# Other PSUM places for the score and maximum tiles around an attention head, and a later first maximum

**Trace summary.** One profiled execution on the slowest core, in us unless ns is written; L12 is line 12 of the kernel. 1 busy time (PEld: TensorE's weight loads), 2 busy tenths in 40 slices (PEclk: granted clock), 3 DMA queues, 4 the chain that ended last, 5 costly groups with the idle time before them and its releaser, 6 DMA issues.

```text
span 963.4 us, 19327 instructions
## 1 busy us (share of the span) xinstructions
PE 925.1 (96%) x8056; PEld 679.9 (71%) x8056; DVE 702.7 (73%) x1467; ACT 400.1 (42%) x515; POOL 239.8 (25%) x351
## 2 busy tenths in 40 slices
PE   6499999999999999999999999999999999999997
PEld 5377788875567778885547878887555777888643
DVE  5679777757778877756787887766667887774763
ACT  3252477532043357743015337764202434774100
POOL 3610444310101244430010234441001123443000
PEclk9699999999999999999999999999999999999999
DMA  9490000020319000030038400003020900002000
GB/s 262 128 2 1 1 3 2 21 70 1 110 22 2 1 2 3 3 89 1 1 110 24 1 1 2 3 2 89 1 87 19 6 1 1 3 2 68 23 1 22
DMA packets 51225, 28.69 MB, mean 30 GB/s; under 512 B 35137, under 2 KB 47810, under 8 KB 50498
## 3 DMA queue, kind: packets, MB, share of 16 engines
q1 hardware_dynamic: 50994, 27.06, 24.3%
q10 hardware_dynamic: 144, 0.39, 0.2%
HBM read 22.99 MB, written 4.33 MB: 28 GB/s over the span
## 4 chain that ended last, share of the span: by engine, by line
PE 89%; DVE 4%; issue 2%; ACT 2%; POOL 1%; DMA 0%; SPq 0%; DVEq 0%; ACTq 0%; POOLq 0%
PE PS L1218 23%; PE PS L1120 15%; PE PS L1139 15%; PE PS L1087 8%; PE PS L1158 5%; PE PS L1160 5%; PE PS L1159 5%; PE PS L1060 5%; PE PS L964 4%; DVE v_sb L811 3%; ACT p_sb L606 1%; PE PS L981 1%; POOL v_lo L407 1%; PE PS L996 1%; PE PS L1006 1%
## 5 line engine op out<-in xcount | busy, mean ns | idle before, releaser
L786 DVE CUSTOM_DVE_ANT_0 PS<-PS,causal_row 128x640 f32<-128x640 f32 (+7 forms) x256 | 192.4, 774 | 81.8 <-PE PS L1087 81.4
L1218 PE MATMUL PS<-qk,o_w 128*128 128x512 f32 x512 | 226.8, 594 | 0.2 <-DVE o_sb L831 0.2
L606 ACT ACTIVATE p_sb<-PS 128x768 f32<-128x768 f32 (+7 forms) x256 | 155.7, 649 | 158.2 <-PE PS L1120 157.7
L1218 PEld LDWEIGHTS PS<-qk,o_w 128*128 128x128 f32 x512 | 94.5, 190 | 107.1 <-issue 103.3
L811 DVE COPY_PREDICATED v_sb<-p_sb,PS 128x512 f32<-128x512 uint32 x224 | 152.9, 739 | 18.2 <-PE PS L1160 15.4
L1139 PE MATMUL PS<-v_sb,p_sb 128*64 128x65 f32 x4608 | 156.6, 224 | 0.0
L1139 PEld LDWEIGHTS PS<-v_sb,p_sb 128*64 128x64 f32 x4608 | 142.7, 138 | 18.4 <-issue 11.9
L427 POOL TENSOR_SCALAR_AFFINE_SELECT p_sb<-p_sb 128x128 f32<-128x128 f32 x256 | 91.4, 368 | 202.5 <-ACT p_sb L606 200.6
L1120 PE MATMUL PS<-q_hl,k_hh 128*128 128x512 f32 (+3 forms) x384 | 119.0, 364 | 6.9 <-ACT p_sb L606 3.6
L874 DVE SCALAR_TENSOR_TENSOR qk<-k_hh,qk 128x1024 f32<-128x1024 f32 x96 | 113.7, 1221 | 12.7 <-PE PS L1218 7.4
L1087 PE MATMUL PS<-k_hh,q_hl 128*128 128x512 f32 (+3 forms) x384 | 105.9, 360 | 3.3 <-issue 3.3
(11 more groups left out here) (140 smaller groups left out, 968.1 us busy)
## 6 DMA issues: line engine op xcount, KB each, us to landing
k_hh<-sel_rows SPq DMA_DIRECT2D x24, 256.0 KB, 5.1
v_lo<-v_lower SPq DMA_DIRECT2D x3, 2048.0 KB, 8.0
x_sb<-x SPq DMA_DIRECT2D x4, 512.0 KB, 4.9
qk<-v_exp SPq DMA_DIRECT2D x1, 2048.0 KB, 9.4
o_w<-o_exp SPq DMA_DIRECT2D x4, 512.0 KB, 13.5
v_lower<-v_lo SPq DMA_DIRECT2D x1, 2048.0 KB, 6.3
q_hl<-sel_rows SPq DMA_DIRECT2D x8, 256.0 KB, 3.9
out<-v_sb SPq DMA_DIRECT2D x4, 512.0 KB, 3.3
```

What stands on the lines that cost most here:

```text
L606: nc.scalar.activation(p_sb[:, h % 2, P_AT[j]:P_AT[j + 1]], src, ACT.Exp, scale=SCALE).then_inc(prob_ready, 1)
L786: v.tensor_tensor_reduce(keys_of, keys_of, causal_row[:, N - 128 * (t + 1):N], 1.0, -3e38, ALU.add, ALU.max, m8[:, h % 2, t:t + 1]).then_i ...
L1218: last = mm(bank(i), o_w[:, n, :], z[:, n % Z_SLOTS, i * 512:(i + 1) * 512], start=n == 0, stop=n == HP * E - 1)
```

**Starting point.**

| what | before |
| --- | --- |
| time, median of 3 runs | 964.55 us (964.44 to 965.64) |
| profiled execution, its time and its span | 965.14 us, 963.4 us |
| TensorE matmul (PE) busy | 925.1 us, 96% |
| VectorE (DVE) busy | 702.7 us, 73% |
| ScalarE (ACT) busy | 400.1 us, 42% |
| chain that ended last, PE's share | 89% |
| PE idle before score tiles, ended by an exponential (ACT L606) | 3.6 us in 8 waits, longest 0.6 |
| PE idle before score tiles, ended by a pick (DVE L811) | 1.0 us in 4 waits |
| PE idle before maximum tiles, ended by nothing that the profile names ("issue") | 3.3 us in 4 waits, longest 0.8 |

**Task.**

```python
q = (x @ w_q).reshape(b, n, HEADS, DIM_HEAD).transpose(0, 2, 1, 3)
k = (x @ w_k).reshape(b, n, HEADS, DIM_HEAD).transpose(0, 2, 1, 3)
gates = jax.nn.sigmoid((x @ w_gate).reshape(b, n, HEADS, EXPERTS).transpose(0, 2, 1, 3))
sel = jnp.argmax(gates, axis=-1)
gm = jax.nn.one_hot(sel, EXPERTS, dtype=x.dtype) * gates
values = jnp.einsum('bhne,ehdk,bnd->bhnk', gm, value_experts, x)
sim = jnp.einsum('bhid,bhjd->bhij', q * SCALE, k)
sim = jnp.where(causal_mask, jnp.finfo(sim.dtype).min, sim)
attn = jax.nn.softmax(sim, axis=-1)
out = jnp.einsum('bhij,bhjk->bhik', attn, values)
out = jnp.einsum('bhne,ehkd,bhnk->bhnd', gm, output_experts, out)
```

**Change tried.** Head 0's large score tiles (key tiles 0 to 3) go to banks 1 and 2 and to banks 3 and 4 in turn, not all to banks 3 and 4. Head 1's maximum tiles of query tiles 4 to 7 all go to banks 6 and 7; before, the odd ones went to banks 1 and 2. The waits follow, and the order of head 0's stage. In the value stage the first maximum tile of head 0 stands behind product 10, not 8, and the second behind product 13, not 12.

```diff
 FIRST_ORDER = (
-    ("max", (4,)), ("score", (0, 1)), ("max", (5,)), ("score", (2,)), ("max", (6,)), ("score", (3,)), ("max", (7,)),
-    ("score", (4, 5)), ("row", ()), ("score", (6, 7)),
+    ("max", (4,)), ("score", (0, 1)), ("max", (5,)), ("score", (2, 3)), ("max", (6,)), ("score", (4, 5)), ("max", (7,)),
+    ("score", (6,)), ("row", ()), ("score", (7,)),
 )
...
-VALUES_MAX = {8: 0, 12: 1, 16: 2, 20: 3, 24: 4, 28: 5, 32: 6, 37: 7}
+VALUES_MAX = {10: 0, 13: 1, 16: 2, 20: 3, 24: 4, 28: 5, 32: 6, 37: 7}
...
             if h == 1:
-                return bank(4 + t % 2) if t < 4 else bank(1 if t % 2 else 6, 2)
+                return bank(4 + t % 2) if t < 4 else bank(6, 2)
             return bank(1, 2) if t >= 4 else bank(0)
 
-        def score_slot(j):
-
-            return (bank(3, 2), 0) if j < 4 else (bank(5), 512)
+        def score_slot(h, j):
+
+            if j >= 4:
+                return bank(5), 512
+            return (bank(1, 2) if h == 0 and j % 2 == 0 else bank(3, 2)), 0
...
                     elif (h, n) == (1, 4):
                         pe.wait_ge(proj_ready, upto(proj_ready, 2 * HP))
+                    elif h == 1 and n >= 5:
+                        pe.wait_ge(max_ready, upto(max_ready, T + n))
                     elif n >= 2:
                         pe.wait_ge(max_ready, upto(max_ready, T * h + n - 1))
                     elif n == 0:
+                        if h == 2:
+                            pe.wait_ge(prob_ready, upto(prob_ready, T - 2))
                         pe.wait_ge(max_ready, upto(max_ready, T * h))
...
                     j = KEY_ORDER[h][n]
-                    if n >= 2:
+                    if h == 0 and n % 2 and n >= 5:
+                        pe.wait_ge(prob_ready, upto(prob_ready, n - 3))
+                    elif n >= 2 and (h or n % 2 == 0):
                         pe.wait_ge(prob_ready, upto(prob_ready, T * h + n - 1))
-                    else:
+                    elif n < 2:
                         if h:
                             pe.wait_ge(prob_ready, upto(prob_ready, T * h))
                         pe.wait_ge(maxrow_in, upto(maxrow_in, 16 * (h + 1)))
-                    dst, off = score_slot(j)
+                    dst, off = score_slot(h, j)
```

More of the change, by code:

```diff
@@ L603, in batch @@
                         act.wait_ge(score_ps, upto(score_ps, T * h + n + 1))
-                        slot, off = score_slot(j)
+                        slot, off = score_slot(h, j)
                         src = slot[:, 128 * j - off:N - off]
```

**Effect.** New time over old: 1.0034, so close to no change.

| what | before | after |
| --- | --- | --- |
| time, median of 8 runs each on the same chip | 964.5 us (963.74 to 965.64) | 967.94 us (966.18 to 969.31) |
| ratio to before, 95% interval | | 1.0034 [1.0023, 1.0045] |
| profiled execution, its time and its span | 965.14 us, 963.4 us | 968.24 us, 966.5 us |
| mean granted TensorE clock, of full speed | 0.990 | 0.987 |
| PE (TensorE) busy | 925.1 us | 927.8 us |

The kernel became slower by 3.4 us, in a measurable way.

A forecast was written before the change was run, and what follows sets the result against it. TensorE, busy 96% of the span, was taken to bound the kernel, so waits removed or added in its order count. Four batches of 0.77 us lost less 0.39 gained gave +1.5 us: 966.0 us, range 963.6 to 967.8.

The forecast's parts named there:

- within 0.2%: Whole kernel: the time stays within 0.2% of the time before; chance 0.53, beside faster 0.10 and slower 0.37.
- Value stage, gain of 0.39 us a batch: Value stage: later first maximum saves a 0.98 us slip; the second waits for VectorE's picks, leaving about 0.4 us gained.
- Head 0, loss of 0.77 us a batch: Head 0's stage: head 1's wide maxima share one place; handovers of 0.85 to 0.95 us delay the next head's maxima 0.77.
- The sum: Four batches, head 0's loss less the value stage's gain: 4 x (0.77 - 0.39) = +1.5 us, nearly no change.
- The way to 967.6 us that was named: Value stage: second maximum's wait takes the whole gain, so 964.55 + 3.1, or 967.6 us, plainly slower.

**Why the prediction was only half right.**

The main cause of the measured 3.4 us, stated outright: a wait of 1.21 us that the change puts ahead of the transposition of head 1's maxima, and behind it a granted clock of half speed (1.2 instead of 2.4 GHz) for 3.41 us, in two of four batches of the profiled execution. These two batches lost 1.29 and 1.46 us more than the others, 2.75 us together; all else that changed, longer waits around head 0 and a shorter value stage, came to +0.6 us. With four matmuls that nobody reads put into that wait in each batch, and the chain of maxima as long as in the changed kernel, the clock did not fall in any batch of the profiled execution and the kernel took 965.73 us instead of 967.94, 1.0006 [0.9997, 1.0015] of the kernel before.

The prediction was 966.0 us with a range up to 967.8; the measured median lies 0.14 us above that range, and "within 0.2%", called the likeliest, did not come. The direction, slower, was right, and so was the account of the waits, up to the size of one. That the time came out so near the range is no merit of that account: its largest part was not in the forecast.

- **Value stage, gain of 0.39 us a batch: right, with its reason.** (The times that the prediction names there, 0.98 us less the way from 63.95 to 64.6, give 0.33; nothing hangs on it.) The first maximum, now placed later, no longer waited, the second waited for VectorE's four picks and reduction and started at 64.33 us in the trace, foreseen near 64.6. The stage became shorter by 0.37 to 0.45 us a batch. With these two positions alone changed the kernel took 963.41 us, 0.9984 [0.9975, 0.9993] of the time before.
- **Head 0, loss of 0.77 us a batch: right mechanism, too large.** With one PSUM place for head 1's wide maximum tiles, TensorE fills it only when VectorE has read the last one. VectorE idled 0.77 and 0.83 us at the two handovers that this adds, where 0.85 and 0.95 were foreseen, and the transposition came 1.48 us later against head 0's score tiles instead of 1.75. Up to the next head's transposition 0.54 to 0.58 us of it were left where the clock held, with 0.77 foreseen. Both terms together make 4 x 0.56 - 1.62 = +0.6 us, not +1.5.
- **The sum: here the step failed.** "4 x (0.77 - 0.39)" counts a wait at its own length and the work behind it at its old durations. It has no term for the clock. The wait was foreseen and placed, but not that the clock would fall behind it in some batches and the 60 output matmuls there take 2.66 us instead of 1.97. The two falls cost 2.75 us, more than the whole forecast change. With the value stage's two positions put back, so head 0's part alone, the kernel took 968.39 us, and its profile has one such fall, in a batch 1.3 us longer than the other three.
- **The way to 967.6 us that was named,** the second maximum's wait taking the whole gain of the value stage, did not happen: the gain was 1.62 us in all, and that the time came near that figure is luck.

The Trainium skill, "TensorE: Matmul & The Clock Gate", section "Terms", gives the penalty as the throttled time times one minus the clock ratio. By that page of the Trainium skill an estimate is 3.41 x 0.5 = 1.7 us a fall; the trace shows 1.29 to 1.46, less, for the matmuls in those 3.41 us did not all double: three maximum matmuls, all at half clock, took 0.95 us instead of 0.65.

What stays open: what decides in which of the batches the clock falls (the second and fourth in one profile, only the fourth in another, with the same wait of 1.21 us in all four), and how many falls the timed executions had, since each of those left only a mean clock. The spread of 966.2 to 969.3 us would fit one to three, which was not shown. Nor was it tried whether the one wait of 1.21 us matters or the sum of TensorE's waits around head 0, which grew as well, from 0.90 to 1.52 us: the extra matmuls shorten both.

**What to carry to other kernels.**

When a change moves waits on a TensorE-bound path, add them up, but also look at how they are spread: here waits of 0.32 and 0.58 us in one stage became 0.31 and 1.21, and behind the long one the clock fell to half in some batches; over the whole kernel the waits had grown by only 0.3 us, since another stage waits less. Look at the granted clock in stretches of a microsecond behind each new wait, not at its mean over the span. And before tiles of several hundred columns are put into one PSUM place to free another, count the handovers: each costs weight load, matmuls and signals between two reductions, here 0.8 us.

**What the runs showed of the hardware.**

- The granted clock fell to half behind an idle stretch of 1.21 us (with one of 0.31 us 0.9 us ahead of it) in an otherwise busy TensorE, and stayed there 3.41 us in each of the three falls recorded. Of the eight such waits in the two profiles without the extra matmuls, three were followed by a fall; with the long stretch filled to 0.23 us, none of four.
- In all four batches of the kernel with the extra matmuls one 512-byte packet of a 4 KB transfer began only as a 16 KB instruction packet ended, and that part landed 3.5 to 3.8 us behind the issue, with 1.8 us in the kernels without them. The instruction packet began 0.1 us ahead of the transfer's in three batches and 0.25 us behind the first of them in one. Four more matmuls a batch were enough to bring the two together; that the one holds the other is read from these times and was not tried.
